# Graph layer kernel: relation 0 in plain products, its row sums and edge words beside them

## The edit

Relation 0 is computed by twenty plain blocks (U0 = 30 blocks now stand ahead of the units), and the block scheme covers relations 1 to 4 (140 units). Relation 0's weight rows are loaded by load_raw and split like those of the later plain blocks. The row sums of x are made during relation 0's plain blocks: four parts of one pair of tiles in two buffers in turn, on VectorE but for one sum on GpSimd, split by ScalarE, and stored whole; ScalarE no longer keeps full copies of x (keep_x). The edges are loaded at the start, and VectorE makes the five pairs' sums and then the edge words without units in between. The first weight pieces of relation 1 are loaded at steps 21 to 28.

```diff
 HK = KT // 2
-SREL = GROUPS[0][1]
+WHOLE = 1
+SREL = GROUPS[0][1] - WHOLE
 ORDER = (1, 2, 6, 7, 4, 5, 3)
 RUNS = [(r, i) for r in range(SREL) for i in ORDER]
 NRUN = len(RUNS)
 UNITS = NRUN * PAIRS
-HALF0 = H_REL + 2 * SREL
+HALF0 = H_REL + 2 * (WHOLE + SREL)
+H_UNITS = H_REL + 2 * WHOLE
+U0 = NT * H_UNITS
 E0 = NT * HALF0
-PH2 = NT + (UNITS + 1) // 2
+PH2 = U0 + UNITS // 2
 SKIP = E0 - PH2
...
-RUN_ENDS_AT = ((18, 3), (19, 3), (20, 7), (21, 7))
-SCATTER_FROM, SCATTER_EACH = 27, 3
+RUN_ENDS_AT = ((19, 3), (20, 3), (22, 3), (23, 3))
+SCATTER_FROM, SCATTER_EACH = 26, 3
...
-SUMS_OUT_AT = (-1, 1, 2, 4, 6)
-SUMS_HI_AT = (8, 9, 11, 12, 13)
+SUMS_HI_AT = (12, 13, 15, 16, 18)
+SUMS_OUT_AT = SUMS_HI_AT
+FIRST_PIECES = (21, 25)
+FIRST_AT = (10, 11, 13, 14, 16)
+FIRST_ROWS = 24
...
-                for half, t, high in ((1, PAIRS + p, 2 * p + 1), (0, p, 2 * p + 2)):
-                    part = slice(2 * half, 2 * half + 2)
-                    sp.wait_ge(sx_hi, high + after_xth)
-                    sp.dma_start(sx_d[p, 0][:, part, :], sx_high(p)[:, part, :].bitcast(I32)).then_inc(
-                        sx_out[p % 2], 16)
-                    sp.wait_ge(sx_summed, 5 * p + 5 - half + after_ln)
-                    sp.dma_start(sx_d[p, 1][:, part, :], kept_t(t).rearrange(
-                        "p (a n) -> p a n", n=HW).bitcast(I32)).then_inc(sx_out[p % 2], 16)
-
-            load_t(0, 0)
+                sp.wait_ge(sx_hi, p + 1 + after_xth)
+                sp.dma_start(sx_d[p, 0], SXH[:].bitcast(I32)).then_inc(sx_out[p % 2], 16)
+                sp.wait_ge(sx_summed, 6 * p + 6 + after_ln)
+                sp.dma_start(sx_d[p, 1], sx_tile(p).bitcast(I32)).then_inc(sx_out[p % 2], 16)
+
...
                     if w + 2 in EARLY_ROWS:
                         for k in EARLY_ROWS[w + 2]:
                             load_raw(raw_next)
                             raw_next += 1
-                if n in (NT - 1,):
-                    store_sums_x(0)
+                while n < U0 and raw_next < min(KT * (h + 1) + min(t, KT) + RAWS, KT * H_UNITS):
+                    load_raw(raw_next)
+                    raw_next += 1
+                if n in SUMS_OUT_AT:
+                    store_sums_x(SUMS_OUT_AT.index(n))
+                for run in range(2):
+                    if 0 <= n - FIRST_PIECES[run] < HK:
+                        load_t(run, n - FIRST_PIECES[run])
+                if n == U0 - 1:
...
                 pool.wait_ge(xtl_ready, p + 1)
-                if p in (1, 2):
-                    pool.wait_ge(xt_ps, NT - 2 + p)
-                if p >= 3:
-                    pool.wait_ge(sx_out[p - 3], 64 + after_first)
-                g.tensor_tensor(kept_t(p), flat(XTH), flat(XTL), ALU.add).then_inc(sx_second, 1)
-
-            def fourth_sum(p):
-
-                s2, s4 = kept_t(p)[:, 0:HW], kept_t(p)[:, HW:D]
-                pool.wait_ge(sx_summed, 5 * p + 3 + after_ln)
-                g.tensor_tensor(s4, s4, s2, ALU.subtract).then_inc(sx_second, 1)
+                if p < 2:
+                    pool.wait_ge(xt_ps, NT)
+                else:
+                    pool.wait_ge(sx_out[p % 2], 32 * (p // 2) + after_first)
+                g.tensor_tensor(sx_tile(p)[:, 0:2, :].rearrange("p a n -> p (a n)"), flat(XTH), flat(XTL),
+                                ALU.add).then_inc(sx_joined, 1)
...
-            for what, p in SECOND:
-                (first_rows if what == "join" else fourth_sum)(p)
-                if (what, p) == ("sum", 1):
-                    low_t(1, 0)
-                    low_t(1, 2)
             for k in range(NLIST):
                 g.dma_start(list_d[k].rearrange("(p c) a -> p (c a)", p=P),
                             weight_list[:].bitcast(I32)).then_inc(listed[k], 16)
 
             def low_unit(w):
 
-                for k in ROWS_AT[w % PAIRS] if PAIRS <= w < UNITS else ():
+                for k in ROWS_AT[w % PAIRS] if 0 <= w < UNITS else ():
                     low_t(w // PAIRS + 1, k)
                 for k in EARLY_ROWS.get(w, ()):
                     low_rows(KT * HALF0 + k)
 
             w_next = 0
             c_next = 0
-            for n in range(NT, NSTEP + 1):
+            for n in range(NSTEP + 1):
                 h, t = divmod(block_at(n), NT)
-                if n < PH2:
+                if 1 <= t <= KT and 4 < n < NT * (H_UNITS - 1):
+                    low_rows(KT * (h + 1) + t - 1)
+                if n in FIRST_AT:
+                    first_rows(FIRST_AT.index(n))
+                if 0 <= n - FIRST_ROWS < HK:
+                    low_t(0, n - FIRST_ROWS)
...
             def sums_x(p):
 
-                s2, s3, s1 = kept_t(p)[:, 0:HW], kept_t(PAIRS + p)[:, 0:HW], kept_t(PAIRS + p)[:, HW:D]
-                dve.wait_ge(xth_ready, kept(PAIRS + p))
-                v.tensor_tensor(s1, s3, s1, ALU.add).then_inc(sx_summed, 1)
-                dve.wait_ge(sx_summed, 5 * p + 1 + after_ln)
-                dve.wait_ge(sx_second, second("join", p))
-                v.tensor_tensor(s3, s2, s3, ALU.subtract).then_inc(sx_summed, 1)
-                dve.wait_ge(sx_summed, 5 * p + 2 + after_ln)
-                v.tensor_tensor(s2, s1, s2, ALU.subtract).then_inc(sx_summed, 1)
+                part = lambda j: sx_tile(p)[:, j, :]
+                flat = lambda a: a[:, PAIRS + p].rearrange("p k n -> p (k n)").bitcast(F32)
+                if p >= 2:
+                    dve.wait_ge(sx_out[p % 2], 32 * (p // 2) + after_first)
+                else:
+                    dve.wait_ge(xt_ps, NT)
+                v.tensor_tensor(sx_tile(p)[:, 2:4, :].rearrange("p a n -> p (a n)"), flat(XTH), flat(XTL),
+                                ALU.add).then_inc(sx_summed, 1)
+                dve.wait_ge(sx_summed, 6 * p + 1 + after_ln)
+                v.tensor_tensor(part(3), part(2), part(3), ALU.add).then_inc(sx_summed, 1)
+                dve.wait_ge(sx_summed, 6 * p + 2 + after_ln)
+                dve.wait_ge(sx_joined, p + 1 + after_rstd)
+                v.tensor_tensor(part(2), part(0), part(2), ALU.subtract).then_inc(sx_summed, 1)
+                dve.wait_ge(sx_summed, 6 * p + 3 + after_ln)
+                v.tensor_tensor(part(0), part(3), part(0), ALU.subtract).then_inc(sx_summed, 1)
+                dve.wait_ge(sx_summed, 6 * p + 4 + after_ln)
+                v.tensor_tensor(part(1), part(1), part(0), ALU.subtract).then_inc(sx_summed, 1)
 
             def sums_lo(p):
 
-                dve.wait_ge(sx_summed, 5 * p + 3 + after_ln)
-                for half, t, high in ((1, PAIRS + p, 2 * p + 1), (0, p, 2 * p + 2)):
-                    all_ = kept_t(t).rearrange("p (a n) -> p a n", n=HW)
-                    dve.wait_ge(sx_hi, high + after_xth)
-                    if half == 0:
-                        dve.wait_ge(sx_second, second("sum", p))
-                    v.tensor_tensor(all_.bitcast(F32R), all_, sx_high(p)[:, 2 * half:2 * half + 2, :].bitcast(F32),
-                                    ALU.subtract).then_inc(sx_summed, 1)
+                dve.wait_ge(sx_hi, p + 1 + after_xth)
+                v.tensor_tensor(sx_tile(p).bitcast(F32R), sx_tile(p), SXH[:].bitcast(F32),
+                                ALU.subtract).then_inc(sx_summed, 1)
...
             lo_x(8)
-            sums_x(0)
             lo_x(9)
-            sums_lo(0)
-            sums_x(1)
-            sums_lo(1)
...
-                next_unit()
                 v.tensor_copy(eword(KEYF), eint(4))
                 v.tensor_copy(eword(TILEF), eint(5))
...
-                units_to(*RUN_ENDS_AT[2 * level])
                 dve.wait_ge(run_ps, 2 * level + 1)
                 ch.step(v.tensor_copy(ends[:, :, 0:EP], ps[0:NG, 0, 0:2 * P].rearrange(
                     "g (a p) -> g a p", a=2)[:, :, 0:EP]))
                 v.tensor_tensor_scan(carry[:, 1:EP + 1], ends[:, 1, 0:EP], ends[:, 0, 0:EP], 0.0, ALU.mult,
                                      ALU.add).then_inc(run_ready, 1)
-                units_to(*RUN_ENDS_AT[2 * level + 1])
                 dve.wait_ge(run_ps, 2 * level + 2)
                 ch.step(v.tensor_copy(run_carry[0:EP, :], ps[0:EP, 0, 2 * P:2 * P + NG]))
                 for g in range(NG):
                     one = v.tensor_tensor_scan(T(COUNTED + g), same, T(IN + g), run_carry[0:EP, g:g + 1],
...
-            next_unit()
-            sums_x(2)
-            sums_lo(2)
-            next_unit(2)
-            sums_x(3)
-            sums_lo(3)
-            next_unit(2)
-            sums_x(4)
-            sums_lo(4)
-            next_unit(2)
-            dve.wait_ge(sx_out[0], 192 + after_first)
-            dve.wait_ge(sx_out[1], 128 + after_first)
+            for p in range(PAIRS):
+                sums_x(p)
+                sums_lo(p)
...
-                    next_unit()
+                    units_to(KEYS_FROM + 2 * t, HK * half)
...
-            for n in range(NT):
+            for n in range(U0):
                 product(n, beside)
             for w in range(UNITS):
```

(155 more changed lines are left out.)

81 lines of the change are left out of this document (29 added, 52 removed).

## The program it belongs to

```python
xn = _layernorm(x)                                  # x: 1250 x 1024, f32
def _rgcn(x, edge_index, edge_type, weight, root, bias):
    src, dst = (edge_index[0], edge_index[1])       # 20000 edges, 8 relations
    msgs = x[src]
    out = x @ root + bias
    for r in range(weight.shape[0]):                # weight: 8 x 1024 x 1024
        mask = (edge_type == r).astype(x.dtype)
        sums = segment_sum(msgs * mask[:, None], dst, num_segments=n)
        cnt = segment_sum(mask, dst, num_segments=n)
        mean = sums / jnp.maximum(cnt, 1.0)[:, None]
        out = out + mean @ weight[r]
    return out
u = _rgcn(xn, ...)
z = concatenate([u, xn], axis=1) @ w_gate + b_gate
x = x + tanh(u) * z + xn * (1 - z) + mix(xn)        # mix: 8 heads of linear attention
x = x + fp4_ffn(_layernorm(x))                      # quantized blocks of 16, silu(gate) * up, down
```

## Where the time went without the edit

| what | value |
|---|---|
| median of three runs | 1575.03 us |
| the profiled execution's own time | 1572.56 us |
| its span | 1570.8 us |
| PE busy | 1484.0 us (94%), 6838 matmuls |
| DVE busy | 1090.0 us (69%) |
| ACT busy | 492.4 us (31%) |
| POOL busy | 818.7 us (52%) |
| HBM traffic | 269.35 MB read, 93.17 MB written, 231 GB/s over the span |
| mean granted TensorE clock | 0.984 of full speed |

### Its profile

One profiled execution on the slowest core, in us unless ns is written; L12 is line 12 of the kernel. 1 busy time (PEld: TensorE's weight loads), 2 busy tenths in 40 slices (PEclk: granted clock), 3 DMA queues, 4 the chain that ended last, 5 costly groups with the idle time before them and its releaser, 6 DMA issues.

```text
span 1570.8 us, 19747 instructions
## 1 busy us (share of the span) xinstructions
PE 1484.0 (94%) x6838; PEld 1206.6 (77%) x6838; DVE 1090.0 (69%) x1613; ACT 492.4 (31%) x748; POOL 818.7 (52%) x692
## 2 busy tenths in 40 slices
PE   6879999989899988997999999999999989999998
PEld 6857777767676765886888888888888777888997
DVE  5676856557767738613879898786676774798986
ACT  5642332242343332332222222222222113334331
POOL 5551276756576651578645455445566644243230
PEclk9989999999999999998999999999999999999999
DMA  6598847748666674766877787777899885542111
GB/s 218 203 340 271 284 131 237 256 143 268 209 219 204 221 251 138 254 242 216 289 239 265 247 274 260 260 258 235 281 363 330 301 297 189 189 168 74 41 41 51
DMA packets 166660, 351.68 MB, mean 224 GB/s; under 512 B 28585, under 2 KB 42144, under 8 KB 166552
## 3 DMA queue, kind: packets, MB, share of 16 engines
q1 hardware_dynamic: 94760, 198.49, 37.3%
q0 software_dynamic: 33056, 83.02, 16.9%
q10 hardware_dynamic: 38736, 68.83, 11.8%
HBM read 269.35 MB, written 93.17 MB: 231 GB/s over the span
## 4 chain that ended last, share of the span: by engine, by line
PE 59%; DVE 15%; issue 9%; DMA 7%; POOL 6%; ACT 3%; ACTq 0%; SPq 0%; POOLq 0%; DVEq 0%
PE ps L2447 26%; PE ps L2470 16%; PE ps L2714 3%; DMA u_sum<-u_rows 3%; PE ps L2765 2%; PE ps L2598 2%; POOL weight_list L1308 2%; PE ps L2723 2%; POOL WL L1241 1%; PE ps L2554 1%; DVE prefix L2103 1%; PE ps L2805 1%; PE ps L2590 1%; DMA edge_words<-in_edge_type 1%; POOL source_rows L1315 1%
## 5 line engine op out<-in xcount | busy, mean ns | idle before, releaser
L2447 PE MATMUL ps<-WH,XTH 128*128 128x512 f32 (+1 forms) x880 | 342.1, 389 | 4.7 <-DVE XTL L1500 4.6
L2447 PE MATMUL ps<-WL,XTH 128*128 128x512 f32 (+1 forms) x880 | 340.1, 387 | 0.0
L2447 PE MATMUL ps<-WH,XTL 128*128 128x512 f32 (+1 forms) x880 | 340.0, 386 | 0.0
L1315 POOL DMA_INDIRECT source_rows<-relation_rows,row_list x180 | 221.0, 1228 | 212.1 <-DVE u_sum L2154 113.8
L2470 PE MATMUL ps<-WH,XTH 128*128 128x512 f32 x700 | 285.8, 408 | 17.4 <-ACT ps L2985 9.2
L2470 PE MATMUL ps<-WH,XTL 128*128 128x512 f32 x700 | 276.6, 395 | 0.0
L2470 PE MATMUL ps<-WL,XTH 128*128 128x512 f32 x700 | 276.6, 395 | 0.0
L1336 POOL DMA_INDIRECT edge_lists<-edge_words x160 | 198.9, 1243 | 56.5 <-issue 42.3
L2447 PEld LDWEIGHTS ps<-WH,XTH 128*128 128x128 f32 x880 | 166.8, 190 | 39.7 <-DVE XTL L1500 6.9
L2447 PEld LDWEIGHTS ps<-WL,XTH 128*128 128x128 f32 x880 | 166.7, 189 | 32.1
L2447 PEld LDWEIGHTS ps<-WH,XTL 128*128 128x128 f32 x880 | 166.4, 189 | 31.8
(11 more groups left out here) (397 smaller groups left out, 2274.7 us busy)
## 6 DMA issues: line engine op xcount, KB each, us to landing
relation_rows<-product_rows ACTq DMA_DIRECT2D x160, 256.0 KB, 4.3
RAW<-in_L_gnn_weight SPq DMA_DIRECT2D x128, 256.0 KB, 5.3
XTH<-x_sums SPq DMA_DIRECT2D x100, 256.0 KB, 3.7
XTL<-x_sums SPq DMA_DIRECT2D x100, 256.0 KB, 4.9
weight_sums<-in_L_gnn_weight SPq DMA_DIRECT2D x40, 256.0 KB, 4.9
weight_differences<-in_L_gnn_weight SPq DMA_DIRECT2D x40, 256.0 KB, 5.7
u_rows<-u_sum SPq DMA_DIRECT2D x20, 512.0 KB, 6.0
RAW<-in_L_gnn_w_gate SPq DMA_DIRECT2D x32, 256.0 KB, 4.8
```

What stands on the lines that cost most here:

```text
L1315: return g.indirect_dma_start(out=XG[:, slot, :].bitcast(F32), out_offset=None, in_=y_d[group], in_offset=bass.IndirectOffsetOnAxis(ap=row ...
L2447: mm = t_.matmul(ps[:, bank, 0:w], a[:, t, k, :], b, start=(k == 0 and j == 0), stop=(k == KT - 1 and j == 2))
```

## Timing with the edit

New time over old: 1.0029, so close to no change.

The kernel after takes 1576.32 us (median of 18 runs, 1571.2 to 1584.11), the kernel before in the same series 1571.38 us (18 runs, 1563.99 to 1579.21). The ratio is 1.0029 with a 95% interval of 1.0016 to 1.0042: no gain, and a loss of 0.3%. The profiled execution of the kernel after has a span of 1572.5 us.

The account below looks back on a forecast made before the run. TensorE was taken to bound the kernel where the change acts, but not at its full rate. Gains of 10 (relation 0), 3 (product 0) and 3 (edge lists) less 2 us of waits gave 14 us: 1561 us, range 1546 to 1577.

Parts of the forecast that it names:

- 2 us of new waits: At the prefix products in relation 0: 2 us counted against the gain, as the sums must be done ahead of fixed steps.
- the strongest way to a slower time: VectorE finishes sums and edge words late, TensorE stands some 20 us at the prefix products, clock drops: about 1582 us.
- the whole 109 us of plain products: Relation 0's twenty plain blocks: row sums and edge words were said to have 109 us beside them.
- The price of relation 0: Twenty plain blocks take 109 us; to three products into relation 1, 109 + 0.7 us, 10 us less than before.
- the 24 us that the units lost: Relation 0 before the change: 120.0 us for 35 units that need about 96 us, most loss around 100 to 120 us.
- Product 0: ScalarE's kept copies of x go, so about 3 us come off product 0.
- the earlier lists: Edge lists start two steps earlier relative to the end of the block phase, counted as 3 us.

## Review

### Why the prediction was wrong

**The main cause.** The change did not pay because TensorE stood 24.0 us at the first prefix product (a small product on the edges' run ends, tied to step 19), waiting for VectorE's edge words, which the new program puts behind all five row sums. The sums ran as one chain of 12 to 14 us a pair. With four of the five pairs left out, and every plain product in place, the wait was gone and the kernel took 1548.87 us instead of 1576.32, 27.4 us less and 1.4% under the kernel before.

**The step that failed.** The forecast was 1561 us, and its sum held "2 us of new waits, since the prefix products stand at fixed steps and the sums must be done ahead of them". That term measured 24.0 us, and about 3 us more for two blocks at a reduced clock right behind waits (6.67 and 7.29 us against 5.46). The mechanism was in the text, as the strongest way to a slower time with some 20 us and 1582 us, but it was kept out of the likeliest case; with the wait that came, the time was 1576.32 us, so this price was some 6 us too high. The mistake was to give the sums and the edge words the whole 109 us of plain products and to add up no chain. The first prefix product stands only 52 us into the plain products (they began at 67.06 us, and TensorE reached that place at 118.9 us), and the chain of the sums ended at 137 us. A pair is sums on VectorE, a split on ScalarE, a low part on VectorE and two stores; the next split needs those stores, which stood in SyncE's queue behind loads of weight rows; and the first split stands behind the evacuation of a block: its input was ready at 68.94 us and it ran at 79.23.

The Trainium skill, "TensorE: Matmul & The Clock Gate", section "Architectural detail: the array is 16× 32×32, not 1× 128×128", says that ScalarE and VectorE work off their queues strictly in order. The trace agrees: the split, ready for 10 us, ran only after the evacuation ahead of it in ScalarE's program.

**The chain, not the place.** With the four prefix products one or two steps later the wait there was gone, but 17.1 us of waits stood at relation 0's later weight rows and at the key products, and the time fell by 5.1 us only. Only placing the first splits one or two steps earlier (and two first sums one step) gave 1564.43 us: the chain began 8.3 us earlier, and its first pair took 9.6 us instead of 13.5, as its stores went out ahead of the weight row loads. A second buffer for the high parts and all stores ahead of the loads, on top of it, gave 1561.01 us, which the noise of the runs does not tell from 1564.43; in the profiled executions the edge words began 12.2 us earlier by the first edit and 2.3 us more by the second. So the late start and the place of the stores weighed more than what the second buffer added; the buffer alone, and the stores alone, were not run.

**What was right.** The price of relation 0: plain blocks cost 5.46 us each, so twenty cost 109 us; with four pairs of sums left out the stage took 117.4 us from its first product (66.83 us) to relation 1 (184.22 us), key products and their wait of about 6 us among them. So the 24 us that the units lost to waits and a low clock before do come back once nothing waits; of the kernels that still make all five sums none came so far, the best being the 1561.01 us above. Product 0 ends 5.6 us earlier, where 3 were forecast, with the copies of x gone; that they are the whole reason was not tested. The work tied to steps behind also has more room: from the first query product to the first plain block behind the units the kernel takes 339.8 us where it took 335.8, although 61 more products of units, 13.9 us at 5.46 for 24, now lie in this stretch. That is 10 us less, where 3 us were forecast from the earlier lists: TensorE stands 16.9 us in it instead of 22.5, and the rest is products that ran slightly slower before, at a mean clock of 0.99 against 1.00. That the earlier lists are the reason was not tested.

**Why it comes out near zero.** In the profiled executions relation 1 begins about 21 us later than before. Some 4 us of key products now lie ahead of that place, and fewer waits behind it give back most of the rest, so the first plain block behind the units comes at 684.1 us against 681.5, and the end at 1572.5 against 1570.8.

### What to carry to other kernels

Work that is moved beside a busy stage has to be priced as a chain: add up the hops from its first input to the instruction of the busy engine that consumes it, with stores and the place of each hop in its engine's order, and lay the end beside the time at which that engine gets there, not beside the end of the stage. Where two jobs share an in-order engine and one of them has a fixed deadline on the bottleneck, the one with the deadline goes first, or the other is kept off its path; here that held for a split behind an evacuation on ScalarE and for stores behind loads in SyncE's queue. When a wait goes away after a consumer is moved, look for it at the next consumers before counting it as saved.

### What the runs showed of the hardware

VectorE's adds of 512 columns took 0.69 us alone and four times that while GpSimd joined two tiles in SBUF. From the timelines of the kernel after, VectorE first (pair 0 beside GpSimd, then pair 1 without it), then GpSimd:

```profile
63.99 2.77 DVE L1498 TENSOR_TENSOR x_rows<-x_rows 128x512 f32<-128x512 f32 x1
...
85.75 0.69 DVE L1498 TENSOR_TENSOR x_rows<-x_rows 128x512 f32<-128x512 f32 x1
```

```profile
62.84 3.37 POOL L1247 TENSOR_TENSOR x_rows<-XTH,XTL 128x1024 f32<-128x1024 f32 x1
```

The add did not just run more slowly, it stood: it ended at 66.76 us, 0.55 us behind the end of GpSimd's instruction at 66.21. Two adds of the third pair say the same, ending at 102.05 and 103.75 us behind GpSimd instructions that ended at 101.50 and 103.20 (GpSimd's spans are rough).

With earlier splits VectorE meets GpSimd more often. With the second buffer for the high parts and earlier splits, the two such adds of a late pair took 2.79 and 1.67 us where each takes 0.69 us alone, 3.1 us more, and this pair took 12.5 us where the one without GpSimd beside it took 9.4. That is part of why this kernel took 1561.01 us and not the 1550 forecast for it; no run kept GpSimd still. The Trainium skill, "SBUF — State Buffer", section "Who interferes with whom", says that a VectorE instruction with two inputs in SBUF contends with a GpSimd instruction that reads SBUF. The trace agrees, with 2.77 us against 0.69.

In the kernel after, the granted clock fell from 1.00 to 0.63 and then 0.50 (the lower of its two levels, 1.2 of 2.4 GHz) in the means of two stretches of 10 us within the 24 us in which TensorE had nothing to do, and was back at 1.00 in the stretch from 150 us; the six products right behind the prefix products took 0.63 to 0.78 us each instead of 0.39.
